# Causal mask by a select on GpSimd, and another order of the attention items

## What was changed

The additive mask products leave `sum_scores`, which now makes each diagonal tile in one product per head. GpSimd sets the masked corner of the exponentials (128 keys by 128 queries, two heads at a time) to zero with a select, and `values` waits for it. The item list now holds chunks 0, 1 and 2 for three of the groups, then chunk 3 for all four, then chunks 2, 1 and 0 of the fourth group. The addition of the output bias on GpSimd moves behind the selects of the first three items.

```diff
--- before.py
+++ after.py
@@ -45,7 +45,8 @@
 KROWS = len(PRODUCTS) * HD
 MROWS = KROWS + 2
 STRIP = 64
-ITEMS = tuple((c, g) for c in range(NC) for g in range(G1))
+ITEMS = tuple((c, g) for c in range(NC - 1) for g in range(G1 - 1)) + tuple((NC - 1, g) for g in range(G1))
+ITEMS += tuple((c, G1 - 1) for c in range(NC - 2, -1, -1))
 NITEM = len(ITEMS)
 LAST_OF = {c: n for n, (c, g) in enumerate(ITEMS)}
 
@@ -73,8 +74,8 @@
         first.setdefault(n, k)
     stacks, needed = [], []
     for c, g in ITEMS:
-        for x in [(0, g, 0), (0, g, 1), (0, g, 2)]:
-            if c == 0 and x not in stacks:
+        for x in [(0, g, 0)] + [(c, g, kind) for kind in (1, 2) if c == 0]:
+            if x not in stacks:
                 stacks.append(x)
         needed.append(len(stacks))
     scores = []
@@ -388,6 +389,7 @@
         st_q = [sem(f"st_q{c}") for c in range(NC)]
         ld_k = sem("ld_k")
         ld_q = [sem(f"ld_q{c}") for c in range(NC)]
+        p2_mask = sem("p2_mask")
         kzero = sem("kzero")
         wt_tr = sem("wt_tr")
         wt_ready = sem("wt_ready")
@@ -464,6 +466,12 @@
             return j - TPC * ITEMS[n][0] >= 2
 
         WIDE = [k < 2 or light(k - 2) for k, part in enumerate(SLOTS) for _ in part] + [False] * len(LAST_SLOTS)
+        MASKED, masked = {}, 0
+        for s, (n, j) in enumerate(STEPS):
+            if j >= TPC * ITEMS[n][0]:
+                masked += 2
+                MASKED[s] = masked
+        BIAS_AT = 2 * TPC * next(n for n, (c, _) in enumerate(ITEMS) if c > 0)
         HALF = GP * NC
         MU = 2 * GP * NC
         assert MU == 2 * FT * NC
@@ -750,10 +758,18 @@
             g.memset(kst[:, :, :, :].rearrange("p h g t -> p (h g t)").bitcast(F32), 0.0).then_inc(kzero, 1)
             g.memset(qst[:, 1:NC].rearrange("p c g a t -> p (c g a t)").bitcast(F32), 0.0).then_inc(qzero, 1)
 
-            pool.wait_ge(nm_ready, G1)
-            pool.wait_ge(wo1_ready, 1)
-            g.tensor_tensor(xt[:, :, :], xt[:, :, :], bo1[:, :].unsqueeze(1).broadcast_to([P, NT, D]), ALU.add)\
-                .then_inc(bias_ready, 1)
+            for s, (n, j) in enumerate(STEPS):
+                off = (j - TPC * ITEMS[n][0]) * P
+                if off < 0:
+                    continue
+                for pair in range(2):
+                    pool.wait_ge(p2_exp, 2 * s + pair + 1)
+                    corner = probs[:, s % 2, 2 * pair:2 * pair + 2, off:off + P]
+                    g.affine_select(corner, corner, [[0, 2], [1, P]], ALU.is_ge, 0.0, 0, -1).then_inc(p2_mask, 1)
+                if MASKED[s] == BIAS_AT:
+                    pool.wait_ge(wo1_ready, 1)
+                    g.tensor_tensor(xt[:, :, :], xt[:, :, :], bo1[:, :].unsqueeze(1).broadcast_to([P, NT, D]), ALU.add)\
+                        .then_inc(bias_ready, 1)
 
 
         @block.tensor
@@ -1113,21 +1129,10 @@
                 off = max(0, j - TPC * c) * P
                 if s >= 1:
                     pe.wait_ge(p2_exp, 2 * s + pair - 1)
-                full = off + P if j >= TPC * c else off
-
-                def part(i, lo, hi, stop):
+                for i in range(2):
                     r = slice(STRIP * i, STRIP * i + MROWS)
-                    return mm(ps[:, 2 + 2 * pair + i, lo:hi], kst[r, i, g, j * P:(j + 1) * P],
-                              qst[r, c, g, pair, lo:hi], start=True, stop=stop)
-
-                if full > off:
-                    for i in range(2):
-                        part(i, off, full, False)
-                    for i in range(2):
-                        last = mm(ps[:, 2 + 2 * pair + i, off:full], identb[:, :], maskkq[:, :], start=False, stop=True)
-                if full < CW:
-                    for i in range(2):
-                        last = part(i, full, CW, True)
+                    last = mm(ps[:, 2 + 2 * pair + i, off:CW], kst[r, i, g, j * P:(j + 1) * P],
+                              qst[r, c, g, pair, off:CW], start=True, stop=True)
                 last.then_inc(p2_mm, 1)
 
             def values(s):
@@ -1136,6 +1141,8 @@
                 c, g = ITEMS[n]
                 off = max(0, j - TPC * c) * P
                 pe.wait_ge(p2_exp, 2 * s + 2)
+                if j >= TPC * c:
+                    pe.wait_ge(p2_mask, MASKED[s])
                 if j == 0 and n >= 1:
                     pe.wait_ge(o_copy, n)
                 for i in range(HPG):
```

## The program it belongs to

```python
q = _rope((x @ Wqa @ Wqb).reshape(b, s, H, D))      # H = 16, D = 8, s = 2048
k = _rope(k); k, v = repeat(k, 4), repeat(v, 4)     # 4 key heads
scores = jnp.einsum('bqhd,bkhd->bhqk', q, k) * scale
scores = jnp.where(causal[None, None], -jnp.inf, scores)
w = jax.nn.softmax(scores, axis=-1)
out = jnp.einsum('bhqk,bkhd->bqhd', w, v).reshape(b, s, E)
return out @ Wout + bout
```

## Where the time went without the edit

| | |
|---|---|
| median of 3 runs | 1230.65 us (1227.99 to 1236.67) |
| the profiled execution | 1230.85 us, span 1229.0 us |
| TensorE matmul busy | 1099.2 us, 89% |
| VectorE busy | 928.7 us, 76% |
| ScalarE busy | 742.2 us, 60% |
| GpSimd busy | 186.8 us, 15% |
| chain that ended last | TensorE 62%, VectorE 26%, ScalarE 5% |

### One profiled run, no edit

One profiled execution on the slowest core, in us unless ns is written; L12 is line 12 of the kernel. 1 busy time (PEld: TensorE's weight loads), 2 busy tenths in 40 slices (PEclk: granted clock), 3 DMA queues, 4 the chain that ended last, 5 costly groups with the idle time before them and its releaser, 6 DMA issues.

```text
span 1229.0 us, 18062 instructions
## 1 busy us (share of the span) xinstructions
PE 1099.2 (89%) x5956; PEld 613.7 (50%) x5971; DVE 928.7 (76%) x1803; ACT 742.2 (60%) x1088; POOL 186.8 (15%) x144
## 2 busy tenths in 40 slices
PE   3897668899999677999999999999996999999998
PEld 2333235577777523333333232222225788888886
DVE  5599998455655576799899999999606788888885
ACT  2635426688788522445566666666784666666664
POOL 0000001499899900100000000000000000000000
PEclk9999777899999876999999999999995899999999
DMA  6000001799997314200000000000000211111001
GB/s 172 1 0 1 1 0 48 158 203 203 209 202 172 132 26 97 51 2 2 2 1 2 1 1 2 1 2 1 1 1 1 97 60 60 60 60 60 1 1 35
DMA packets 39521, 65.44 MB, mean 53 GB/s; under 512 B 14622, under 2 KB 30782, under 8 KB 34126
## 3 DMA queue, kind: packets, MB, share of 16 engines
q1 hardware_dynamic: 39446, 64.43, 21.5%
HBM read 61.17 MB, written 3.11 MB: 52 GB/s over the span
## 4 chain that ended last, share of the span: by engine, by line
PE 62%; DVE 26%; ACT 5%; issue 4%; POOL 2%; DMA 1%; SPq 0%; DVEq 0%; POOLq 0%; ACTq 0%
PE ps L929 10%; PE ps L930 10%; PE ps L931 10%; PE ps L1142 9%; PE ps L1071 7%; DVE arena_b L1902 6%; PE ps L1120 5%; DVE arena_b L1649 3%; PE ps L1127 2%; POOL parts L741 2%; PE ps L1084 2%; DVE arena_b L1830 1%; PE ps L791 1%; DVE arena_b L1663 1%; ACT arena_b L1462 1%
## 5 line engine op out<-in xcount | busy, mean ns | idle before, releaser
L1462 ACT ACTIVATE arena_b<-ps 128x1024 f32<-128x1024 f32 (+3 forms) x320 | 273.8, 894 | 154.2 <-PE ps L1120 130.6
L929 PE MATMUL ps<-parts 128*128 128x512 f32 x640 | 253.2, 396 | 10.1 <-POOL parts L741 7.6
L930 PE MATMUL ps<-parts 128*128 128x512 f32 x640 | 250.0, 391 | 0.0
L931 PE MATMUL ps<-parts 128*128 128x512 f32 x640 | 249.8, 390 | 0.0
L1902 DVE TENSOR_REDUCE arena_b<-ps 128x1 f32<-128x512 f32 x384 | 238.3, 681 | 9.8 <-PE ps L1071 8.4
L1071 PE MATMUL ps<-arena_a 48*128 48x512 bf16 (+7 forms) x820 | 179.0, 311 | 12.8 <-DVE arena_b L1902 4.5
L741 POOL TENSOR_TENSOR parts<-arena_b,parts 128x512 fp32r<-128x512 f32 x128 | 166.7, 1311 | 62.7 <-ACT parts L1392 58.1
L1142 PE MATMUL ps<-arena_b 128*32 128x512 f32 (+3 forms) x1280 | 151.1, 544 | 0.0
L1830 DVE SCALAR_TENSOR_TENSOR arena_b<-ps,arena_a 128x512 f32<-128x512 f32 x128 | 87.0, 688 | 80.5 <-PE ps L931 80.4
L1120 PE MATMUL ps<-arena_a 50*128 50x512 bf16 (+3 forms) x832 | 139.3, 311 | 7.9 <-DMA arena_a<-arena_b 4.0
L1071 PEld LDWEIGHTS ps<-arena_a 48*128 48x128 bf16 (+1 forms) x832 | 60.3, 96 | 170.7 <-DVE arena_b L1902 104.7
(11 more groups left out here) (270 smaller groups left out, 1140.1 us busy)
## 6 DMA issues: line engine op xcount, KB each, us to landing
arena_a<-root_weights SPq DMA_DIRECT2D x60, 512.0 KB, 6.6
arena_b<-expert_weights SPq DMA_DIRECT2D x7, 1024.0 KB, 6.1
arena_a<-q_parts SPq DMA_DIRECT2D x36, 64.0 KB
wslot<-in_L_ffn_up_w SPq DMA_DIRECT2D x8, 256.0 KB, 7.0
wslot<-in_L_ffn_down_w SPq DMA_DIRECT2D x8, 256.0 KB, 7.6
wslot<-in_L_ffn_w_gate SPq DMA_DIRECT2D x8, 256.0 KB, 2.9
wslot<-in_L_ffn_w_up SPq DMA_DIRECT2D x8, 256.0 KB, 3.2
wslot<-in_L_ffn_w_down SPq DMA_DIRECT2D x8, 256.0 KB, 3.8
```

What stands on the lines that cost most here:

```text
L929: mm(bank, w(0), x(0), start=start, stop=False)
L930: mm(bank, w(0), x(1), start=False, stop=False)
L931: return mm(bank, w(1), x(0), start=False, stop=stop)
L1462: a(probs[:, s % 2, 2 * pair:2 * pair + 2, off:CW], ps[:, 2 + 2 * pair:4 + 2 * pair, off:CW], ACT.Exp, scale=scale).then_inc(p2_exp, 1)
```

## Measured

The edit saved 1.3% of the run time.

| | before | after |
|---|---|---|
| median | 1229.32 us (4 runs, 1227.23 to 1236.67) | 1216.54 us (4 runs, 1209.43 to 1226.75) |
| ratio on record | | 0.9874 (95% interval 0.9824 to 0.9923); of the two medians 0.9896 |
| profiled execution, span | 1229.0 us | 1219.8 us |
| attention stage in it | 437.0 us (486.2 to 923.2) | 418.5 us (495.6 to 914.1) |

What follows compares the result with a forecast made beforehand. The prediction took VectorE's row maxima to bound the second attention's bulk and ScalarE's exponentials its end. Minus 25 (order), minus 3 (lighter diagonal steps), plus 10 (selects, fills, denser start) gave about minus 18: 1212 us, range 1198 to 1230.

Steps and rivals of the forecast that it cites:

- VectorE sets the pace of the bulk, ScalarE that of the end: Second attention: 681 ns row maxima on VectorE pace the bulk; once score blocks run out, ScalarE's exponentials set 2.05 us a step.
- The last 40 steps: Steps from the last item of chunk 3 to the end: about 75 us at ScalarE's pace, VectorE idling about 13 us.
- The order takes 25 us off: End of the second attention: 84 score blocks fill VectorE's idle time, 13 us idle instead of 37.6, about 25 us off.
- Lighter diagonal steps are worth about 3 us: Diagonal steps: mask products and split 128-column products leave TensorE, shortening little where VectorE is 96% busy, about 3 us.
- The selects show about 6 us: GpSimd selects, estimated 0.65 us each, between diagonal exponentials and value products in 64 steps: mostly hidden, some 6 us show.
- Added fills of the maxima and a denser start cost 4 us: New item order: a few added fills of the maxima cost about 2 us, a denser start about 2.
- The other side, selects of 1.3 us or more that hold TensorE's queue, 1244 us: Slower case: selects hold TensorE 0.6 us in 64 diagonal steps, 38 us more against 25 less; slower by over 1%: 0.09.

## Review

### Why the time came out as it did, and where the forecast's steps failed

An item here is the attention of one chunk of 512 queries for one group of four heads (the items of chunk 3 are the longest); a step of it treats one tile of 128 keys. Score blocks are the products whose row maxima VectorE takes ahead, for a later item. The front is the items ahead of the third item of chunk 3.

The main cause: the kernel was 1.0 to 1.3% faster (medians; ratio on record 0.9874, interval 0.9824 to 0.9923), and its attention stage fell from 437.0 to 418.5 us, because TensorE was relieved of the mask products and of the split of the diagonal score products (the two were not taken apart). Without that relief the new order brings little: with the order alone the stage took 436.5 us (kernel ratio 1.0023, 0.9979 to 1.0068), with the select alone 427.3 (0.9888, 0.9828 to 0.9948), with both 418.5. The stage times are of one execution each, and a lower clock in single items moved them (44.1 us at 0.96 beside 42.6 at 1.00 in one such item); the medians of the whole kernel do not separate the select alone (1218.45 us) from both (1216.54), but the fastest executions stand in the same order as the stages: 1226.75 us before, 1224.04 with the order alone, 1216.47 with the select alone, 1209.43 with both. Of the 18.5 us, 9.7 are the relief by itself, and 8.3 more come only when relief and order act together (an estimated 4 of the 8.3, or somewhat less, are a lower clock of TensorE in two items of the run with the order alone: one took 45.4 us at 0.96, beside 42.0 before and 42.6 with both, the last 10.2 at 0.83, beside 8.0 at 1.00 with both).

Where the two meet is at the end. By stretches:

| us | before | order alone | select alone | both |
|---|---|---|---|---|
| the eleven items that stay in front | 302.3 | 301.0 | 294.0 | 292.6 |
| third item of chunk 3 | 36.8 | 39.7 | 35.6 | 37.8 |
| fourth item of chunk 3 | 31.1 | 37.0 | 31.6 | 34.7 |
| the three items that move | 66.8 | 58.8 | 66.1 | 53.4 |

(With the order alone, an estimated 2.4 us of the first row and up to 2.2 of the last are lower clock. The three items that move, those of the fourth group in chunks 0, 1 and 2, ran in front in the old order, 12.9, 21.7 and 32.2 us before, 13.0, 21.3 and 31.9 with the select alone, and are taken out of the stretch there.) The move takes VectorE's work off the front and puts it beside the end. With masks on TensorE it saves 8.0 us on the three items, 1.3 in front, and gives 8.8 back on the two big ones. With selects it saves 12.7 and 1.4 and gives 5.3 back. The fourth item of chunk 3 and the item after it are TensorE's: with VectorE's maxima taken over half of the columns they stayed at 34.7 and 28.5 us, while with the select used only from the third item of chunk 3 on they took 34.8 and 28.4 us, beside 37.0 and 30.8 with mask products. (In the two short items behind them TensorE was busy 13.92 of 16.9 and 6.10 of 8.0 us; what limits those was not tested.)

Point by point:

- *VectorE sets the pace of the bulk, ScalarE that of the end.* The first half holds in part: maxima over half of the columns took 25.5 us off the front of the new kernel, but only 16.7 off the front of the kernel before, with TensorE close behind. The second fits the kernel before, whose last item had ScalarE at work for 27.32 of 31.1 us, and failed for the new one: the forecast kept ScalarE's pace also once score blocks stand beside the last steps, and there TensorE sets it (34.30 us of matmuls in an item of 34.7, ScalarE 28.85). The last 40 steps took 88.1 us, not about 75.
- *The order takes 25 us off.* This is the step that failed most: 0.5 us alone (about 5 with the clock set aside), 8.8 on top of the select. The forecast counted VectorE's idle time at the end as free room, without asking what TensorE pays for the blocks that fill it. It expected VectorE to idle 13 us in the last 40 steps, after 37.6 (by its rows 37.5) in the last 60 us before; VectorE worked 54.75 of the 88.1 us and idled 33.4.
- *Lighter diagonal steps are worth about 3 us.* They were worth 9.7 alone. A VectorE that works 28.80 of 30.00 us in one stretch was read as the only limit, though the same row has TensorE at 29.16; over the old kernel's whole stretch up to the end of the second item of chunk 3 VectorE worked 332.6 of 369.1 us, and taking the mask products off TensorE shortened that stretch by 9.0 us with VectorE's work unchanged.
- *The selects show about 6 us.* They show some 2 at most, by estimate: the stage took 419.3 us without any select and 418.5 with them, and 366.2 and 367.9 if two items are left out that ran at a lower clock without the selects. One takes 406 ns, not the estimated 650, which had been scaled from a subtraction with two inputs (1311 ns for 512 elements). The Trainium skill's page "GPSIMD Engine Reference", section "Engine selection", says that GpSimd is about 2x slower than VectorE for two-input elementwise work, while one-input work is roughly at line rate. The traces agree with the first (the two-input subtraction of 512 elements took 1311 ns on GpSimd and 680 on VectorE), and in direction with the second (1.59 ns an element for the select, 2.56 for the subtraction).
- *Added fills of the maxima and a denser start cost 4 us.* The three added fills took 0.3 us in all, and the items in front became 1.3 or 1.4 us shorter with the new order.
- *The other side, selects of 1.3 us or more that hold TensorE's queue, 1244 us.* It did not come: 406 ns, and 0.5 us in all for which value products waited last for a select.

The forecast's sum of minus 18 us stands beside minus 18.5 in the stage and minus 12.8 between the medians, so 1212 us lay close to 1216.5. That was luck in good part: an order worth much less than forecast was made up by a relief worth more and by selects and fills that cost little.

### What to carry to other kernels

Idle time of one engine is room only if the others that feed it have room there too: before moving work into it, add up what the move costs the feeder in the same stretch. Two changes that each take one of two close limits away should be priced together, since the second may be worth little until the first is made. Cutting one engine's work in a run, and reading which stretches shrink, tells the limit of each stretch better than busy shares do.

### What the runs showed of the hardware

Behind one short wait TensorE's clock fell in some executions and stayed in others. In the run with the new order and selects only in the last five items, the busy time by stretch (columns: length, PE, PEld, DVE, ACT, POOL with counts, TensorE clock, DMA share, GB/s):

```profile
765.00:770.00 5.00, 4.95 (x41) 1.59 (x41) 3.89 (x7) 3.10 (x4) 0.00 (x0) 1.00 0.00 0
770.00:775.00 5.00, 3.69 (x32) 1.08 (x25) 2.68 (x8) 4.08 (x5) 0.00 (x0) 0.94 0.00 0
775.00:780.00 5.00, 5.00 (x27) 1.15 (x24) 2.74 (x5) 2.05 (x2) 0.00 (x0) 0.50 0.01 3
...
785.00:790.00 5.00, 5.00 (x31) 1.19 (x27) 3.20 (x6) 1.38 (x3) 0.00 (x0) 0.50 0.00 0
...
794.60:800.00 5.40, 5.19 (x37) 1.44 (x38) 5.36 (x14) 3.82 (x6) 0.00 (x0) 1.00 0.01 3
```

TensorE had stood idle for 1.26 us, from 773.29 to 774.55. The timelines of ScalarE and of TensorE in that run:

```profile
771.09 1.94 ACT L1480 ACTIVATE arena_b<-ps 128x1024 f32<-128x1024 f32 x2 [0.32 <-PE ps L1136]
773.06 1.39 ACT L1440 ACTIVATE arena_a<-ps,onerow 64x512 bf16<-64x512 f32 x2
```

```profile
774.55 0.81 PE L1087 MATMUL ps<-arena_a 48*128 48x512 bf16 x2 [1.26 <-issue]
```

ScalarE's copy of a stack of keys (L1440, two halves) ends at 774.45 us, and the score blocks that need it start at 774.55. In the old order this stack is made at the start; in the new one its group first appears among the items of chunk 3, and the copy stands behind two exponentials in ScalarE's queue. Here the clock fell to 0.50, the lower level of 1.2 GHz, from 775 to 790 us, with TensorE busy all the while, and the item took 50.8 us. The same wait of 1.26 us stands in all five profiled runs with the new order. With the whole change, and with it and the maxima over half of the columns, the clock stayed at 1.00 through that item; with the order alone it was 0.81 in the 5 us from 780 us, and without any mask 0.66 in the 5 us from 775 us. In the three runs with the old order, which lack the wait, every 10 us from 500 to 880 us had a clock of 1.00. So the wait and the lower clock go together in three runs of five; that the wait is the cause is not shown, and an earlier copy of the stack was not tried.

A row maximum over 512 columns in PSUM took 682 ns and one over 256 columns 417 ns, so that half the columns save 39% of the time.
